# Dot products of gathered rows: sixteen fused operations, or one broadcast multiplication and one row sum

## The chip, the cores and the metric

One core of one Trainium2 chip. The metric is the device time of the kernel in microseconds (us); before the change it was 3382.05 us, the median of three runs (3339.16 to 3388.33 us).

## What is computed

An audio tower for 4 sequences of 746 frames with 128 channels, all in float32: a convolution with batch norm, masked attention, a product-key memory layer, top-16 attention, and a mixture of 8 experts. The change lies in the memory layer. For each token it picks 64 rows of two tables and computes:

```
x = jnp.einsum('nd,nhkd->nhk', q_tok, w_down)    # w_down = table[indices], 64 rows of 128
x = jax.nn.gelu(x)
vals = x * jax.nn.softmax(best_s, axis=-1)
out = jnp.einsum('nhk,nhkd->nd', vals, w_up)
```

## The kernel before

Tokens are taken in 24 tiles of 125, one token to a partition. For each tile GpSimd gathers the 64 table rows of every token by 64 indirect DMAs, each of which brings one row of 256 floats (down and up) to each partition; a ring in SBUF holds four quarters of 16 rows. VectorE ranks the keys, makes the dot products with the down rows, and adds the result to the stream. ScalarE scales the up rows and TensorE sums them. A quarter of the ring is free for the next tile's gathers when its sum has been added. The memory layer runs in steps beside other work: the tiles of the first sequence beside the masked attention (from about 412 us), the others beside the top-16 attention (from about 1110 us), where generators alternate one piece of memory work with one piece of top-16 work on VectorE. Each engine works through its own instructions in program order.

Of the kernel before, what the change touches and what calls it, by code (L numbers as in the profile page):

```python
# [18 lines left out]
ALU = mybir.AluOpType  # L19
ACT = mybir.ActivationFunctionType  # L20
AX = mybir.AxisListType
# [4 lines left out]
C = 128  # L26
ROWS = 125
# [19 lines left out]
RING = 16  # L47
# [15 lines left out]
def audio_tower(nc, t):  # L63

    with ExitStack() as ctx:
        def sb(name, shape, dt=F32):
            return ctx.enter_context(nc.sbuf_tensor(name, shape, dt))

        def sem(name):
            return ctx.enter_context(nc.semaphore(name))  # L70
# [51 lines left out]
        q_cur = sb("q_cur", [ROWS, C])  # L122
        xdot = sb("xdot", [ROWS, PK_ROWS])
# [48 lines left out]
        pk_self = sem("pk_self")  # L172
# [46 lines left out]
        G = arena[:, :].rearrange("p (k r d) -> p k r d", k=4, r=RING)  # L219
# [795 lines left out]
        def _(dve):  # L1015
# [201 lines left out]

            def pk_dots(c, n):
                dve.wait_ge(gathered[c], n * 256 + 256)
                for r in range(RING):  # L1220
                    if r == RING // 2:
                        yield
                    down = G[0:ROWS, c, r, 0:C]
                    k = RING * c + r
                    ins = dve.tensor_tensor_reduce(down, down, q_cur[:, :], 1.0, 0.0, ALU.mult, ALU.add,  # L1225
                                                   xdot[:, k:k + 1])
                ins.then_inc(pk_self, 1)
                yield
                dve.wait_ge(pk_self, 1)
                dve.sem_inc(pk_self, -1)  # L1230
# [32 lines left out]
            def pk_mix_piece(u, n):  # L1263
                if u == 0:
                    yield from pk_keep(n)
                if u in (0, 1, 4, 5):
                    yield from pk_dots({0: 0, 1: 1, 4: 2, 5: 3}[u], n)
                if u in (1, 5):
                    yield from pk_gelu_in(u // 4)
                if u in (2, 6):  # L1270
                    yield from pk_gelu_out(u // 4)
# [46 lines left out]
            for j in range(2 * B):  # L1318
# [4 lines left out]
                ins = dve.bn_stats(stats[:, j, :], yT[:, at:at + HALF])  # L1323
# [114 lines left out]
            for p in range(2):  # L1438
                ins = dve.memset(idx[p][:, :], 0)
# [91 lines left out]
            for n in range(NT):  # L1531
                ins = dve.max(top_p[:, n, :], lg[:, n, :])
# [3 lines left out]
            for i in range(2):  # L1536
                ins = dve.tensor_tensor(p_i[:, i, :], top_p[:, :, i], lg_m[:, :], ALU.mult)
# [134 lines left out]
```

## Times and profile before

| what | value |
|---|---|
| median of three runs | 3382.05 us |
| span of the profiled execution | 3387.5 us |
| TensorE (PE) busy | 2695.1 us, 80% |
| VectorE (DVE) busy | 2095.4 us, 62% |
| GpSimd (POOL) busy | 1831.1 us, 54% |
| ScalarE (ACT) busy | 1525.2 us, 45% |
| POOL busy on the 1536 gathers of L1592 | 1514.1 us |
| 1110 to 2500 us: POOL busy on gathers | 1045.1 us, 1047 gathers |
| 1690 to 2040 us: DVE busy | 294.5 us of 350 |
| 1690 to 2040 us: POOL busy | 268.0 us of 350 |

The issue of an indirect DMA is itself an instruction of GpSimd with a duration; between two of them lies a gap that the profile calls "issue". A wait is put down to what released it. A busy share over the whole span mixes stages with different limits.

### The profile page before, as it was taken

To read this page: it belongs to the slowest core of one execution; us is meant where nothing else is said; L and a number is where in the kernel's file an instruction comes from. 1 tells how busy PE (TensorE), PEld (TensorE's weight loads), DVE (VectorE), ACT (ScalarE), POOL (GpSimd) and SP (SyncE) were. 2 spreads that over 40 slices of the span, in tenths; PEclk is the share of its full clock that TensorE was granted. 3 is DMA by queue.
4 is the path that set the end of the run, shared out by engine and by line. 5 is a ranking of instruction groups with operands and counts; after the bars stand their busy time and mean duration, and the time that the engine had idled before them with its cause. 6 is when DMAs were issued, how large, how long until landed. Compare 5 with 4: busy or idle time off the path is not lost. (4 is left out here: it accounts for less than half of the span.)

```text
span 3387.5 us, 45539 instructions
## 1 busy us (share of the span) xinstructions
PE 2695.1 (80%) x12080; PEld 1807.1 (53%) x12080; DVE 2095.4 (62%) x8095; ACT 1525.2 (45%) x3235; POOL 1831.1 (54%) x1780
## 2 busy tenths in 40 slices
PE   1896898998984777877677776767866899879997
PEld 0454456665664555655555565555655555554443
DVE  1312344435444788887788888788876666437775
ACT  0231243443442454544445544444554545326665
POOL 0000633654565777777677777677772222107775
PEclk9555567666676777777777777777778666669999
DMA  2000322322232333333333333333332000000000
GB/s 59 6 8 2 100 57 60 96 80 69 81 95 76 100 103 103 106 104 103 92 104 105 105 104 101 93 104 104 105 104 83 6 4 5 2 0 1 0 0 19
DMA packets 86431, 224.27 MB, mean 66 GB/s; under 512 B 29089, under 2 KB 34364, under 8 KB 85942
## 3 DMA queue, kind: packets, MB, share of 16 engines
q0 software_dynamic: 73728, 201.42, 20.7%
q1 hardware_dynamic: 12469, 20.12, 2.5%
q8 instruction: 100, 1.64, 0.2%
q14 instruction: 134, 1.09, 0.1%
HBM read 210.49 MB, written 1.53 MB: 63 GB/s over the span
## 5 line engine op out<-in xcount | busy, mean ns | idle before, releaser
L1592 POOL DMA_INDIRECT arena<-in_tables,idx x1536 | 1514.1, 986 | 1050.5 <-POOLq L1589 600.0
L415 PE MATMUL psum<-att,v_b 125*17 125x125 f32 x3392 | 593.5, 338 | 1.2 <-PEq L412 1.0
L387 PE MATMUL psum<-qk_slot 16*125 16x512 f32 x384 | 281.1, 819 | 278.9 <-PEq L385 278.9
L402 PE MATMUL psum<-ident,att 125*125 125x125 f32 x1696 | 375.8, 363 | 125.7 <-PEq L396 125.0
L820 ACT ACTIVATE arena<-arena,vals 125x128 f32<-125x128 f32 x1536 | 463.5, 395 | 19.5 <-ACTq L816 19.5
L402 PEld LDWEIGHTS psum<-ident,att 125*125 125x125 f32 x1696 | 295.0, 250 | 313.1 <-issue 311.1
L446 PE MATMUL psum<-arena,ident 125*125 125x128 f32 x3072 | 452.9, 318 | 0.9 <-PEq L444 0.4
L446 PEld LDWEIGHTS psum<-arena,ident 125*125 125x125 f32 x3072 | 442.0, 232 | 17.1 <-issue 14.8
L415 PEld LDWEIGHTS psum<-att,v_b 125*17 125x17 f32 x3392 | 371.4, 119 | 148.4 <-issue 44.6
L1225 DVE CUSTOM_DVE_ANT_0 arena<-arena,q_cur 125x128 f32<-125x128 f32 x1536 | 338.6, 286 | 152.4 <-DMA arena<-in_tables,idx 150.6
L1055 DVE CUSTOM_DVE_ANT_0 att<-psum,mask 125x125 f32<-125x125 f32 (+2 forms) x192 | 100.5, 525 | 464.8 <-DVEq L1052 464.5
L1610 POOL TENSOR_TENSOR att<-att 128x500 f32<-128x500 f32 x192 | 238.3, 1245 | 201.9 <-POOLq L1609 201.6
L1560 DVE TENSOR_TENSOR att<-psum,arena 128x1000 f32<-128x1000 f32 x192 | 230.1, 1200 | 110.8 <-DVEq L1559 110.5
L748 ACT ACTIVATE att<-att,negmax 125x746 f32<-125x746 f32 x144 | 132.1, 917 | 311.8 <-ACTq L747 311.8
L1009 ACT ACTIVATE att<-att,cols 128x1000 f32<-128x1000 f32 x192 | 215.4, 1128 | 104.2 <-ACTq L1008 104.1
L381 PE MATMUL psum<-qk_slot 16*125 16x375 f32 (+3 forms) x384 | 248.8, 746 | 8.1 <-PEq L376 8.1
L387 PEld LDWEIGHTS psum<-qk_slot 16*125 16x125 f32 x384 | 70.8, 229 | 332.5 <-issue 332.2
L1603 POOL TENSOR_TENSOR att<-att,arena 125x746 f32<-125x746 f32 x48 | 78.5, 1635 | 283.7 <-POOLq L1601 283.7
L776 ACT COPY att<-psum 125x125 f32<-125x125 f32 (+2 forms) x192 | 86.7, 452 | 295.8 <-ACTq L773 295.6
L699 PE MATMUL psum<-att,arena 128*128 128x500 f32 x384 | 193.8, 586 | 7.5 <-PEq L698 7.4
L683 PE MATMUL psum<-xT,arena 128*128 (+1 forms) x384 | 192.7, 585 | 1.2 <-PEq L359 1.2
L756 ACT COPY att<-psum 125x746 f32<-125x746 f32 x192 | 150.2, 782 | 42.3 <-ACTq L754 41.4
(191 smaller groups left out, 3475.5 us busy)
## 6 DMA issues: line engine op xcount, KB each, us to landing
arena<-in_tables,idx POOLq DMA_INDIRECT x1536
qk_slot<-QKb SPq DMA_DIRECT2D x64, 93.8 KB, 2.8
arena<-in_W SPq DMA_DIRECT2D x2, 2048.0 KB, 10.4
o_cm<-o_half SPq DMA_DIRECT2D x128, 23.4 KB
sums<-o_half SPq DMA_DIRECT2D x128, 1.5 KB
arena<-in_x SPq DMA_DIRECT2D x5, 268.1 KB
out<-h_tok SPq DMA_DIRECT2D x4, 312.5 KB
mask<-in_mask SPq DMA_DIRECT2D x1, 793.5 KB
```

The source lines that it names most:

```text
L381: pe.matmul(s0_bank[n % 3][0:ROWS, 0:w], lhsT, k_slot[s][:, 0:w], start=True, stop=True).then_inc(s_ready, 1)
L387: pe.matmul(bank[first][0:ROWS, :], lhsT, k_slot[s][:, 0:512], start=True, stop=True)
L402: ins = pe.transpose(dst, pr[n % 3][:, ROWS * c:ROWS * (c + 1)], ident[0:ROWS, 0:ROWS])
L415: ins = pe.matmul(bank[BANK_O][0:VW, ROWS * (i % 3):ROWS * (i % 3 + 1)], v_b[:, h, c, :], pt[n % 2][:, ROWS * c:ROWS * (c + 1)], start=(c ...
L446: ins = pe.matmul(sum_bank, ident[0:ROWS, 0:ROWS], G[0:ROWS, c, r, C:2 * C], start=(r == 0), stop=(r == RING - 1))
L699: pe.matmul(y_bank[parity][:, 0:GROUP], w2[:, m, :], g_sum[m % FF_RING], start=(m == 0), stop=(m == FCH - 1)).then_inc(chunk_done, 1)
L820: ins = act.activation(up, up, ACT.Copy, scale=vals[:, k:k + 1])
L1009: act.activation(zg[m % FF_RING], zg[m % FF_RING], ACT.Gelu, bias=col("b1", m)).then_inc(g_ready, 1)
L1225: ins = dve.tensor_tensor_reduce(down, down, q_cur[:, :], 1.0, 0.0, ALU.mult, ALU.add, xdot[:, k:k + 1])
L1560: dve.tensor_tensor(zg[m % FF_RING], bank[m % FF_RING][:, 0:GROUP].unsqueeze(1).to_broadcast([C, 2, GROUP]), gate[:, :, bass.ds(g * GROUP, ...
L1592: pool.indirect_dma_start(out=G[:, c, r, :], out_offset=None, in_=t["tables"], in_offset=bass.IndirectOffsetOnAxis(ap=idx[p][:, k:k + 1], ...
L1610: pool.tensor_tensor(g_sum[m % FF_RING], zg[m % FF_RING][:, 0, :], zg[m % FF_RING][:, 1, :], ALU.add).then_inc(gs_ready, 1)
```

## The change

Instead of 16 fused multiply-and-sum operations of 128 elements, each with one sum, a quarter gets one multiplication of 16 x 128 elements by the token's vector, which is broadcast over the 16 rows, and then one sum over the last axis that writes 16 sums. The point at which VectorE takes up other work lies between the two; the sum waits for the multiplication by a semaphore.

```diff
             def pk_dots(c, n):
                 dve.wait_ge(gathered[c], n * 256 + 256)
-                for r in range(RING):
-                    if r == RING // 2:
-                        yield
-                    down = G[0:ROWS, c, r, 0:C]
-                    k = RING * c + r
-                    ins = dve.tensor_tensor_reduce(down, down, q_cur[:, :], 1.0, 0.0, ALU.mult, ALU.add,
-                                                   xdot[:, k:k + 1])
-                ins.then_inc(pk_self, 1)
+                down = G[0:ROWS, c, :, 0:C]
+                dve.tensor_tensor(down, down, q_cur[:, :].unsqueeze(1).to_broadcast([ROWS, RING, C]),
+                                  ALU.mult).then_inc(pk_self, 1)
+                yield
+                dve.wait_ge(pk_self, 1)
+                dve.sem_inc(pk_self, -1)
+                dve.tensor_reduce(xdot[:, RING * c:RING * (c + 1)], down, AX.X, ALU.add).then_inc(pk_self, 1)
                 yield
                 dve.wait_ge(pk_self, 1)
                 dve.sem_inc(pk_self, -1)
```

## Rows read from the trace of the kernel before

**Rows 1.** Waits of POOL, 1110 to 2500 us: total us, times, longest us.

```profile
POOL arena L1592 <- issue: 305.6, 999, 1.5
POOL arena L1592 <- POOLq L1589: 39.2, 48, 11.1
```

**Rows 2.** DVE groups by form, 1300 to 2500 us: busy us, mean ns | idle before.

```profile
L1225 DVE CUSTOM_DVE_ANT_0 arena<-arena,q_cur 125x128 f32<-125x128 f32 x904 | 199.9, 286 | 102.2 <-DMA arena<-in_tables,idx 102.1
...
L1089 DVE SCALAR_TENSOR_TENSOR att<-att 125x746 f32<-125x746 f32 x115 | 107.0, 930 | 14.5 <-DVEq L1088 14.5
...
L1170 DVE TENSOR_TENSOR onehot<-onehot,i8f 125x512 f32<-125x512 f32 x28 | 18.0, 683 | 0.3
```

**Rows 3.** Timeline, 1279 to 1283.5 us: start us, duration us, engine, line, operation.

```profile
1279.81 1.28 DVE L1170 TENSOR_TENSOR onehot<-onehot,i8f 125x512 f32<-125x512 f32 x2
1280.11 2.65 POOL L1592 DMA_INDIRECT arena<-in_tables,idx  x1 [0.30 <-issue]
1281.01 0.93 DVE L1089 SCALAR_TENSOR_TENSOR att<-att 125x746 f32<-125x746 f32 x1
```

## The prediction

> The change acts from 412 to 2571 us. From 1110 to 2500 us GpSimd sets the pace: 999 of its 1,047 idle gaps are its own issue of about 0.3 us, and it waits for others for 39.2 us of 1,390 us [rows 1]. A quarter of 16 gathers costs it 16 x (1.0 + 0.3) = 20.8 us. Before that stretch attention leaves GpSimd waiting, so a slower quarter is mostly absorbed there.
>
> VectorE gets slower, not faster. A dot occupies it 199.9 / 904 = 0.22 us, 3.5 us a quarter. From 512 to 746 elements a pass goes from 0.68 to 0.93 us, about 1.06 ns an element [rows 2]; a pass over 2,048 elements would take about 2.3 us, and there are two: 4.6 us, 1.1 us more a quarter, 105 us over 96 quarters. But it waited 102 us for gathers in 1,200 us, 1.8 us a quarter [rows 2], so in the gather-bound stretch this fits into idle time.
>
> What reaches the end is another thing. A gather usually takes 0.95 us; one that started while VectorE ran multiplications with two operands from SBUF took 2.65 us, and ended 0.9 us after the last of those operations was over [rows 3]. I read this as gathers held back while such an operation runs. The 16 short dots leave gaps every 0.2 us. One pass of 2.3 us leaves none: with a gather starting every 1.3 us, the first inside it waits 1.0 to 2.3 us, say 1.5 us net. About 71 quarters are gathered while GpSimd sets the pace: 71 x 1.5 = 107 us. Some of this vanishes in the waits at block ends, so I take 95 us: 3,382 + 95 = 3,477 us.
>
> The strongest way to the other side: the long multiplication does not hold back gathers more than the dots did, or they pass at its start; then the extra VectorE time hides behind the gathers, and the kernel ends at about 3,385 us, within 2%.
>
> I predict 3,475 us, range 3,380 to 3,530 us; faster by over 2%: 0.02, within 2%: 0.34, slower by over 2%: 0.64.

## The result and the profile after

The changed kernel takes 3463.55 us (median of four runs, 3457.34 to 3476.05 us); the kernel before, beside it, 3367.62 us. The ratio is 1.0298, with an interval of 1.0227 to 1.0368: slower by 3%. In a second comparison it was 1.0312 (1.0265 to 1.0358), 3463.43 us against 3363.96 us. Each ratio is estimated from all runs of the two kernels but the few slow ones, so it differs a little from the quotient of the medians beside it.

The profile page of the changed kernel: busy time of the engines, then the gathers, the multiplication and the sum (busy us, mean ns | idle before).

```profile
span 3457.9 us, 42755 instructions
...
PE 2684.0 (78%) x12080; PEld 1795.0 (52%) x12080; DVE 2192.7 (63%) x5215; ACT 1523.6 (44%) x3235; POOL 1957.5 (57%) x1780
...
L1591 POOL DMA_INDIRECT arena<-in_tables,idx x1536 | 1640.5, 1068 | 994.9 <-POOLq L1588 544.4
...
L1221 DVE TENSOR_TENSOR arena<-arena,q_cur 125x2048 f32<-125x2048 f32 x96 | 219.5, 2287 | 177.9 <-DMA arena<-in_tables,idx 176.9
...
L1226 DVE TENSOR_REDUCE xdot<-arena 125x16 f32<-125x2048 f32 x96 | 218.2, 2273 | 3.3 <-DVEq L1225 0.5
```

VectorE works 97 us longer (2192.7 against 2095.4 us), but GpSimd's busy time grew more, by 126 us (1957.5 against 1831.1 us), although not one of its instructions was touched. All of that is in the gathers: 1640.5 us against 1514.1 us.

The waits of GpSimd in the changed kernel, 1110 to 2500 us, the stretch of [rows 1] (total us, times, longest us):

```profile
POOL arena L1591 <- issue: 288.7, 944, 1.5
POOL arena L1591 <- POOLq L1588: 33.4, 45, 11.5
POOL arena L1591 <- DVE idx L1181: 0.3, 1, 0.3
```

GpSimd waits for others no more than before (33.7 against 39.2 us in 1,390 us); it issues 990 gathers in this stretch instead of 1,047. It still sets the pace, and each quarter costs it more.

The timeline of the changed kernel around one multiplication, two-operand as those of [rows 3] (start us, duration us):

```profile
1659.03 2.28 DVE L1221 TENSOR_TENSOR arena<-arena,q_cur 125x2048 f32<-125x2048 f32 x1
1659.44 2.70 POOL L1591 DMA_INDIRECT arena<-in_tables,idx  x1 [0.30 <-issue]
1661.23 0.93 DVE L1079 MAX8 m<-att 125x8 f32<-125x746 f32 x1
1662.08 2.27 DVE L1226 TENSOR_REDUCE xdot<-arena 125x16 f32<-125x2048 f32 x1
1662.44 0.95 POOL L1591 DMA_INDIRECT arena<-in_tables,idx  x1 [0.30 <-issue]
1663.69 0.95 POOL L1591 DMA_INDIRECT arena<-in_tables,idx  x1 [0.30 <-issue]
```

The gather that starts 0.41 us into the multiplication ends at 1662.14 us, 0.83 us after the multiplication's end (1661.31 us). The next gathers, which start inside or around the row sum, take their usual 0.95 us. Going through the whole timeline, 93 of the 96 multiplications have such a gather of over 1.2 us, and each ends 0.81 to 0.83 us after the multiplication, whenever it began. Together the gathers that start during multiplications exceed the usual 0.946 us by 138.8 us, 1.45 us for each.

The Trainium skill, SBUF — State Buffer, section "Who interferes with whom", says that a VectorE instruction with two SBUF inputs contends with a GpSimd instruction that reads SBUF. This agrees with the traces here, if the gather's indices, which lie in SBUF, are such a read. The same section of the Trainium skill reports a probe in which `tensor_tensor` did not stall a DMA, and infers that descriptor generation needs the write interface alone. For this indirect gather the measurement says otherwise: 93 of 96 multiplications held one.

### The profile page after: what moved, and what is told of

It is laid out like the page before. It is cut to its first block and busy times, and to the rows that moved or that the text cites. A ratio compares the mean times of both kernels' runs of the same rounds, so it can differ in the third digit from the quotient of the medians.

```text
span 3457.9 us, 42755 instructions
## 1 busy us (share of the span) xinstructions
PE 2684.0 (78%) x12080; PEld 1795.0 (52%) x12080; DVE 2192.7 (63%) x5215; ACT 1523.6 (44%) x3235; POOL 1957.5 (57%) x1780
## 3 DMA queue, kind: packets, MB, share of 16 engines
q0 software_dynamic: 73728, 201.42, 20.4%
## 5 line engine op out<-in xcount | busy, mean ns | idle before, releaser
L1591 POOL DMA_INDIRECT arena<-in_tables,idx x1536 | 1640.5, 1068 | 994.9 <-POOLq L1588 544.4
L387 PE MATMUL psum<-qk_slot 16*125 16x512 f32 x384 | 291.4, 847 | 336.6 <-PEq L385 336.4
L402 PE MATMUL psum<-ident,att 125*125 125x125 f32 x1696 | 373.5, 362 | 138.8 <-PEq L396 137.7
L446 PE MATMUL psum<-arena,ident 125*125 125x128 f32 x3072 | 443.3, 313 | 0.6 <-PEq L444 0.4
L446 PEld LDWEIGHTS psum<-arena,ident 125*125 125x125 f32 x3072 | 432.2, 228 | 17.3 <-issue 14.9
L1221 DVE TENSOR_TENSOR arena<-arena,q_cur 125x2048 f32<-125x2048 f32 x96 | 219.5, 2287 | 177.9 <-DMA arena<-in_tables,idx 176.9
L1009 ACT ACTIVATE att<-att,cols 128x1000 f32<-128x1000 f32 x192 | 215.3, 1128 | 104.1 <-ACTq L1008 103.9
L381 PE MATMUL psum<-qk_slot 16*125 16x375 f32 (+3 forms) x384 | 239.0, 719 | 8.5 <-PEq L376 8.5
L1226 DVE TENSOR_REDUCE xdot<-arena 125x16 f32<-125x2048 f32 x96 | 218.2, 2273 | 3.3 <-DVEq L1225 0.5
## 6 DMA issues: line engine op xcount, KB each, us to landing
qk_slot<-QKb SPq DMA_DIRECT2D x64, 93.8 KB, 2.8
```

The source lines that it names most:

```text
L381: pe.matmul(s0_bank[n % 3][0:ROWS, 0:w], lhsT, k_slot[s][:, 0:w], start=True, stop=True).then_inc(s_ready, 1)
L387: pe.matmul(bank[first][0:ROWS, :], lhsT, k_slot[s][:, 0:512], start=True, stop=True)
L402: ins = pe.transpose(dst, pr[n % 3][:, ROWS * c:ROWS * (c + 1)], ident[0:ROWS, 0:ROWS])
L446: ins = pe.matmul(sum_bank, ident[0:ROWS, 0:ROWS], G[0:ROWS, c, r, C:2 * C], start=(r == 0), stop=(r == RING - 1))
L1009: act.activation(zg[m % FF_RING], zg[m % FF_RING], ACT.Gelu, bias=col("b1", m)).then_inc(g_ready, 1)
L1221: dve.tensor_tensor(down, down, q_cur[:, :].unsqueeze(1).to_broadcast([ROWS, RING, C]), ALU.mult).then_inc(pk_self, 1)
```

## The experiments

All six kernels are summed up in the table behind them. "Gather-bound part" is the time from the start of the 513th gather (tile 9 of 24) to the start of the last. In the comparison of the four variants the kernel before took 3344.97 us.

### One more long multiplication

```diff
                 ins.then_inc(pk_self, 1)
                 yield
                 dve.wait_ge(pk_self, 1)
                 dve.sem_inc(pk_self, -1)
+                down = G[0:ROWS, c, :, 0:C]
+                dve.tensor_tensor(down, down, q_cur[:, :].unsqueeze(1).to_broadcast([ROWS, RING, C]),
+                                  ALU.mult).then_inc(pk_self, 1)
+                dve.wait_ge(pk_self, 1)
+                dve.sem_inc(pk_self, -1)
```

> The kernel before with one more multiplication of 2,048 elements per quarter behind its 16 fused dots (the product is written over rows that nobody reads again). Held gathers: a gather that has started waits for the end of the multiplication, as 93 of 96 did in the changed kernel, so gathers take about 1,070 ns in the mean against 986 and the kernel takes about 3,465 us, as the changed one does. VectorE load: VectorE gets 2.3 us more a quarter, twice what the change added, so the time rises too, to 3,460 us or more. This run is to be read against the one with an extra sum.

Measured: 3506.07 us, ratio 1.0459 (1.0389 to 1.0529). One place of its timeline:

```profile
1641.18 2.28 DVE L1232 TENSOR_TENSOR arena<-arena,q_cur 125x2048 f32<-125x2048 f32 x1
1642.08 2.20 POOL L1597 DMA_INDIRECT arena<-in_tables,idx  x1 [0.30 <-issue]
```

Again the gather ends 0.82 us after the multiplication; 94 of the 96 added multiplications hold one. The fused dots are all still there, so the hold comes with the multiplication and not with the loss of the dots. The time is 40 us above the one that held gathers alone were expected to give, although the kernel before was 23 us faster in this comparison.

### One more row sum instead

```diff
                 dve.sem_inc(pk_self, -1)
+                down = G[0:ROWS, c, :, 0:C]
+                dve.tensor_reduce(spare[:, :], down, AX.X, ALU.add).then_inc(pk_self, 1)
+                dve.wait_ge(pk_self, 1)
+                dve.sem_inc(pk_self, -1)
```

> The kernel before with one more row sum over the same 2,048 elements per quarter at the same place (one tensor read, 16 values written to a spare tile). VectorE is busy for the same 2.3 us a quarter more as with the extra multiplication. Held gathers: the sum reads only one tensor from SBUF and holds nothing back; gathers stay at 980 to 1,000 ns and the kernel takes 3,365 to 3,400 us. VectorE load: the same as with the extra multiplication, 3,460 us or more.

Measured: 3413.64 us, ratio 1.0175 (1.0110 to 1.0241). One place of its timeline:

```profile
1664.72 2.27 DVE L1233 TENSOR_REDUCE spare<-arena 125x16 f32<-125x2048 f32 x1
1664.80 0.95 POOL L1597 DMA_INDIRECT arena<-in_tables,idx  x1 [0.30 <-issue]
1666.05 0.94 POOL L1597 DMA_INDIRECT arena<-in_tables,idx  x1 [0.30 <-issue]
```

Two gathers start inside the sum and are not held; none of the 96 sums holds one. VectorE's busy time is that of the run before (2309.1 against 2313.0 us), place and length of the added operation too, and yet the kernel is 92 us faster. That is what holding costs.

The sum also writes less than the multiplication, 16 values instead of 2,048. The kernel before shows that writing is not what holds a gather. Its top-16 attention has a pass that reads one tensor of 746 elements, beside 8 maxima, and writes 746, here with a gather that starts inside it:

```profile
1275.79 0.92 DVE L1075 MATCH_REPLACE8 att<-m,att 125x746 f32<-125x746 f32 x1
1276.27 0.94 POOL L1592 DMA_INDIRECT arena<-in_tables,idx  x1 [0.30 <-issue]
```

There are 288 such passes (L1075 and L1083), and 184 gathers start in them, up to 0.25 us before their ends; none takes over 0.96 us. The attention's last pass is as long (L1089, 0.93 us) but reads two such tensors: of 89 gathers that start in it, 80 end 0.82 us after it and take up to 1.62 us.

But the kernel with the extra sum is 1.75% slower than before, and its 3413.64 us lie above the 3,365 to 3,400 us that the theory of held gathers allowed: 2.3 us more VectorE work in each quarter does not hide completely.

### The multiplication in 16 short ones

```diff
-                dve.tensor_tensor(down, down, q_cur[:, :].unsqueeze(1).to_broadcast([ROWS, RING, C]),
-                                  ALU.mult).then_inc(pk_self, 1)
+                for r in range(RING):
+                    part = G[0:ROWS, c, r, 0:C]
+                    ins = dve.tensor_tensor(part, part, q_cur[:, :], ALU.mult)
+                ins.then_inc(pk_self, 1)
```

> The changed kernel with its multiplication cut into 16 of 128 elements, the one sum of 2,048 kept. Held gathers: if the hold ends with each operation, a gather waits 0.2 us at most, the mean gather is about 960 to 1,000 ns, and the kernel takes 3,365 to 3,410 us although VectorE works 1 us a quarter longer than in the changed kernel; if operations that follow each other without a gap hold it through, the time stays near 3,465 us. VectorE load: slower than the changed kernel, about 3,500 us.

Measured: 3446.75 us, ratio 1.0279 (1.0214 to 1.0345). Its timeline (x16: sixteen operations in one row), and its gathers on the page:

```profile
1705.69 3.33 DVE L1223 TENSOR_TENSOR arena<-arena,q_cur 125x128 f32<-125x128 f32 x16
1706.27 0.95 POOL L1593 DMA_INDIRECT arena<-in_tables,idx  x1 [0.30 <-issue]
1707.53 2.32 POOL L1593 DMA_INDIRECT arena<-in_tables,idx  x1 [0.30 <-issue]
```

```profile
L1593 POOL DMA_INDIRECT arena<-in_tables,idx x1536 | 1605.3, 1045 | 1035.1 <-POOLq L1590 582.2
```

The second gather ends at 1709.85 us, 0.83 us after the end of the last of the sixteen. Short multiplications that follow each other closely hold such a gather through, in 73 of 96 quarters, and it takes up to 3.23 us in all. So the 0.2 us bound was wrong as a rule. It is not wrong everywhere: the first gather, which starts 0.58 us into the same sixteen, takes its usual 0.95 us. Of the 65 gathers that start in the first 0.9 us of a group none takes over 1.10 us; of the 129 that start later 73 are held to the end of the last one. Why the early ones pass is open.

### The multiplication in four

```diff
-                dve.tensor_tensor(down, down, q_cur[:, :].unsqueeze(1).to_broadcast([ROWS, RING, C]),
-                                  ALU.mult).then_inc(pk_self, 1)
+                for r in range(0, RING, 4):
+                    part = G[0:ROWS, c, r:r + 4, 0:C]
+                    ins = dve.tensor_tensor(part, part, q_cur[:, :].unsqueeze(1).to_broadcast([ROWS, 4, C]),
+                                            ALU.mult)
+                ins.then_inc(pk_self, 1)
```

> The changed kernel with its multiplication cut into 4 of 512 elements (0.6 us each). Held gathers, with a hold that ends with each operation: about a quarter to a half of the added gather time stays, the mean gather is about 1,000 to 1,020 ns, and the kernel takes 3,385 to 3,430 us. VectorE load: as the changed kernel or slightly slower, 3,465 to 3,480 us, since VectorE's work is the same and some issue is added.

Measured: 3392.31 us, ratio 1.0110 (1.0038 to 1.0182). Its timeline, and its page:

```profile
1710.75 2.53 DVE L1223 TENSOR_TENSOR arena<-arena,q_cur 125x512 f32<-125x512 f32 x4
1710.85 1.40 POOL L1594 DMA_INDIRECT arena<-in_tables,idx  x1 [0.30 <-issue]
```

```profile
L1594 POOL DMA_INDIRECT arena<-in_tables,idx x1536 | 1526.1, 994 | 1040.5 <-POOLq L1591 587.8
...
L1223 DVE TENSOR_TENSOR arena<-arena,q_cur 125x512 f32<-125x512 f32 x384 | 241.8, 690 | 80.4 <-DMA arena<-in_tables,idx 79.4
```

The gather ends at 1712.25 us, 1.03 us before the last of the four pieces ends: it was let go between pieces, 0.82 us after the first had ended. The longest gather of the run takes 1.73 us. VectorE does the arithmetic of the changed kernel, with 22 us more for the pieces (241.8 against 219.5 us), yet most of the slowdown is gone. VectorE's load as the main cause is ruled out: with it alone the ratio had to be that of the changed kernel, 1.03, or more.

### Both kernels once more

Both are unchanged; they were run for second traces and a second comparison.

> The kernel before, unchanged, for a second trace. In the first one, TensorE's granted clock from 700 to 1042 us was 0.67, against 0.75 in the changed kernel, and the first 512 gathers were issued by 1,212 us against 1,201 us. Held gathers alone: the gather-bound part, from the 513th gather to the last, again takes about 1,352 us, and the part before it moves with the clock, 1,190 to 1,215 us. VectorE load as a cost of its own in the masked attention: the part before it is about 1,180 us or less, clearly shorter than the 1,200 us and more that every kernel with more VectorE work showed. Ratio 1.00.

> The changed kernel, unchanged, beside the kernel before and for comparison with its version with the product in four pieces (1.011). Held gathers: the gather-bound part again takes about 1,434 us, and the ratio is 1.02 to 1.035, above that of the product in four pieces by about 0.02. VectorE load: the ratio equals that of the product in four pieces, 1.011, since both put nearly the same work on VectorE.

Measured: the kernel before 3361.48 us, ratio 0.9996 (0.9961 to 1.0031); the changed kernel 3463.43 us, ratio 1.0312 (1.0265 to 1.0358). The 513th and the last gather on the timelines of the kernel before:

```profile
1185.54 0.95 POOL L1592 DMA_INDIRECT arena<-in_tables,idx  x1 [0.30 <-issue]
...
2536.02 0.95 POOL L1592 DMA_INDIRECT arena<-in_tables,idx  x1 [0.30 <-issue]
```

and of the changed kernel:

```profile
1202.33 0.95 POOL L1591 DMA_INDIRECT arena<-in_tables,idx  x1 [0.30 <-issue]
...
2637.56 0.95 POOL L1591 DMA_INDIRECT arena<-in_tables,idx  x1 [0.31 <-issue]
```

The gather-bound part repeats within 2 us in both kernels. The part before it does not: 1185.5 and 1211.8 us in the two traces of the kernel before, with a mean granted TensorE clock of 0.74 and 0.67 from 700 to 1042 us. So it neither confirms nor excludes a cost there.

The choice of the 513th gather leaves out a tile in which GpSimd already sets the pace. The 449th gather, the first of tile 8, in the second traces of the kernel before and of the changed kernel:

```profile
1102.85 0.95 POOL L1592 DMA_INDIRECT arena<-in_tables,idx  x1 [0.85 <-POOLq L1589]
```

```profile
1110.60 0.95 POOL L1591 DMA_INDIRECT arena<-in_tables,idx  x1 [0.80 <-POOLq L1588]
```

From it to the last gather are 68 quarters. They take 1436.1 and 1433.2 us before and 1525.1 and 1527.0 us after the change, 89 to 94 us more.

| kernel | ratio | before the 513th gather, us | gather-bound part, us | gathers in it, us | longer gaps in it, us | from the 449th to the last gather, us |
|---|---|---|---|---|---|---|
| before, first and second trace | 1 | 1211.8, 1185.5 | 1352.2, 1350.5 | 1020.3, 1018.1 | 21.2, 21.6 | 1436.1, 1433.2 |
| changed, first and second trace | 1.030, 1.031 | 1201.0, 1202.3 | 1433.9, 1435.2 | 1102.9, 1101.2 | 20.4, 23.1 | 1525.1, 1527.0 |
| extra multiplication | 1.046 | 1233.0 | 1446.9 | 1113.4 | 22.7 | 1535.9 |
| extra sum | 1.018 | 1220.0 | 1378.0 | 1025.0 | 42.3 | 1461.8 |
| 16 short multiplications | 1.028 | 1217.7 | 1422.2 | 1085.6 | 25.7 | 1513.0 |
| four multiplications | 1.011 | 1199.7 | 1366.4 | 1029.7 | 26.0 | 1452.0 |

"Gathers in it" adds up the durations of the 1,024 gathers of the part; "longer gaps" adds up what the gaps between them have beyond 0.31 us.

## Why the prediction was right

**Main cause: held gathers.** GpSimd sets the pace of the top-16 attention by the issue of its gathers, about 0.95 us and a gap of 0.3 us each. The change puts one multiplication of 2.29 us, with both inputs in SBUF, into each quarter, and a gather that starts during it is not done until 0.82 us after it ends. In the changed kernel 93 of 96 multiplications held one. Over the last 1,088 gathers, which are 68 quarters, this makes the gathers 89.8 us longer (1174.5 against 1084.7 us), and the time from the first of them to the last grew by 89.0 us (1525.1 against 1436.1 us). In a second pair of traces these were 92.2 and 93.8 us. That is most of the slowdown of 96 to 99 us.

**The proof that it is the hold and not VectorE's time.** One multiplication of 2,048 elements added to each quarter of the kernel before gave 3506.1 us. A row sum over the same elements at the same place, with nearly equal busy time of VectorE (2309.1 against 2313.0 us), gave 3413.6 us, 92 us less; none of the sums held a gather, and 94 of the 96 multiplications did. That the sum writes less does not explain it: in the kernel before, 184 gathers start in top-16 passes that read one tensor of 746 elements and write as much, and none is held; of 89 that start in a pass of the same length that reads two, 80 are. With the change's multiplication cut into four of 512 elements, VectorE's work stayed and the gathers' mean fell from 1,068 to 994 ns; that kernel was 1.1% slower than before (interval 0.4 to 1.8%) instead of 3%. The Trainium skill, SBUF — State Buffer, section "Who interferes with whom", says that `tensor_reduce` never contends with GpSimd on this chip; the row sums here agree, with 0 of 96.

**The price of the operations was right.** Two passes were put at 2.3 us each from the slope between 512 and 746 elements; they took 2.29 and 2.27 us. VectorE's busy time was to grow by 105 us and grew by 97 us.

**The hold was read right from one gather.** The prediction took a gather of 2.65 us, said to end 0.9 us after the last two-operand operation beside it, as held back by such operations. It ended 0.82 us after the end of a top-16 pass that reads two tensors, as the held gathers of the changed kernel do after their multiplication.

**The net hold of each quarter was put too high.** The prediction took 71 quarters at 1.5 us net, 107 us. The hold is 1.45 us per multiplication, but the 263 gathers beside the fused dots had also run 8.6 us over their usual 0.946 us in all. And those that end 0.82 us after the top-16 pass with two inputs run over by 36.8 us instead of 43.7 us. With some smaller differences the net of the whole kernel is 126.4 / 96 = 1.32 us (gathers busy 1640.5 against 1514.1 us). GpSimd set the pace in 68 quarters or a little more, and in these it came to 89 to 94 us.

**"Some of it vanishes in the waits at block ends" was wrong.** In that part GpSimd's gaps beyond the usual 0.3 us were 21.2 and 21.6 us in all before and 20.4 and 23.1 us after: nothing was absorbed there.

**"A slower quarter is mostly absorbed before that stretch" fits, and leaves a small rest open.** The first 448 gathers run 37 us longer after the change (466.0 against 429.4 us, and 466.3 against 429.1 us). Yet the 449th starts only 7.8 us later in the pair of traces whose spans lie at the medians (3361.1 and 3461.9 us), and 18.1 us earlier in the other, with a mean granted TensorE clock of 0.67 before and 0.75 after from 700 to 1042 us. The medians differ by 96 to 99 us and the part behind by 89 to 94 us, so some 2 to 10 us come from elsewhere. A cost of VectorE's longer work beside the masked attention fits this number, and the three kernels with the most VectorE work start the 449th gather at 1127 to 1144 us. But the spread between two traces of the kernel before (1103 and 1128 us) is as large, and the cost is not shown.

**"The extra VectorE time fits into idle time" holds only for an addition as small as this one.** The version with the multiplication cut into four, 1.2 us more of VectorE work a quarter than before the change, lengthened the time of the last 1,088 gathers by 16 to 19 us, of which 11 to 14.5 us are longer gathers. With 2.3 us more (the row sum added to the kernel before) it grew by 26 to 29 us while the gathers grew by only 5 to 8 us: GpSimd's gaps beyond 0.3 us doubled, from 21 to 42 us in all.

**"The 16 short dots leave gaps every 0.2 us" is not the whole reason.** Beside the fused dots no gather takes over 1.07 us, as if each hold ended with its dot. But shortness alone does not save the gathers. Sixteen plain multiplications of 128 elements, put in place of the long one, held a gather to the end of the last in 73 of 96 quarters; it took up to 3.23 us, and the kernel stayed 2.8% slower. In the first 0.9 us of such a group all 65 gathers passed in 1.10 us or less. The fused dots start every 0.21 us, the plain ones every 0.20 us. Each fused dot is followed by an instruction that reads its accumulator, and the plain ones have nothing between them; whether that instruction is what lets the gather pass was not tried.

That the sum came out so near is in part luck. The prediction put the held gathers at 107 us, 13 to 18 us above the 89 to 94 us that they cost, took off 12 us for waits that absorbed nothing, and left out what came before that stretch: 95 us against 96 to 99 us measured. Its 3,475 us lie 11 us above the measured 3463.55 us because it started from 3,382 us, while the kernel before took 3367.62 us beside the changed one.

## What to carry to other kernels

Where GpSimd issues gathers without a pause, look at which VectorE operations read two tensors from SBUF, and at the durations of single gathers while they run; a mean of 0.99 us hides single ones of 2.65 us. Merging many short fused operations into one long multiplication can slow an engine that the diff does not touch, and VectorE's own time says nothing of it. Test it with a row sum of the same length, which reads only one tensor: here that alone separated 92 us of holding from VectorE's load.

## What was not expected of the hardware

- A held gather always ended 0.81 to 0.83 us after the end of the multiplication, whether it had started 0.1 or 1.3 us into it; it takes 0.95 us when it is not held.
- Sixteen multiplications in close order, one every 0.2 us, held a gather to the end of the last one only if it started over 0.9 us into them, and then in 73 of 129 cases, while four of 0.6 us let it through between them (longest gather 3.23 against 1.73 us). Why the shorter ones are worse is open.
- The row sum and the top-16 passes that read one tensor hold no gather: in the extra row sum of 2.27 us two gathers of 0.95 and 0.94 us began. This does not go for every operation with one tensor. Gathers that start in the `TENSOR_SCALAR` of 750 elements, which reads one tensor and a value or two for each partition, are held in some cases, as here in the kernel before, where the gather ends 0.82 us after it:

```profile
1615.89 0.67 DVE L1474 TENSOR_SCALAR att<-att,cols 128x750 f32<-128x750 f32 x1 [7.45 <-DVEq L1472]
1616.17 1.21 POOL L1592 DMA_INDIRECT arena<-in_tables,idx  x1 [0.30 <-issue]
```
